# A transformer block on one core: in slots without a tile, the attention's row norm on ScalarE instead of VectorE

## The edit

In slots for which `turns_late` holds, the norm of the unit of slot g - 4 leaves VectorE's program. ScalarE does it as one activation (Identity, with the reciprocal root as scale and an offset as bias), behind its exponentials and the two copies of turned tiles. The offset, minus mean times reciprocal root, is a third instruction of GpSimd's `spread`, made for every unit, so the semaphore of the root (`rs_done`) now counts two a unit, and VectorE's norm in the other 35 slots waits for the second. `residual` and `spread` wait for the norm that last read their buffers, since that may now be on another engine.

```diff
-            def spread(u):
+            def spread(u, v):
 
                 a, n = u.kind, u.buf
                 pool.wait_ge(mv_done[a], u.count())
+                if v:
+                    pool.wait_ge(yn_ready[v.kind], v.count())
                 pool.tensor_tensor(veps[n][:, :], mv[n][:, 1:2], eps[:, 0:1], ALU.add).then_inc(ve_done[a], 1)
                 pool.wait_ge(ve_done[a], u.count())
                 pool.tensor_tensor(rstd[n][:, :], veps[n][:, :], minus_half[:, 0:1], ALU.pow).then_inc(rs_done[a], 1)
+                pool.wait_ge(rs_done[a], 2 * u.count() - 1)
+                pool.tensor_scalar(shift[n][:, :], mv[n][:, 0:1], rstd[n][:, :], -1.0, ALU.mult, ALU.mult).then_inc(rs_done[a], 1)
...
+            def norm(u, v):
+
+                a, n = u.kind, u.buf
+                act.wait_ge(rs_done[a], 2 * u.count())
+                if u.count() > 1:
+                    act.wait_ge(yn_ready[a], u.count() - 1)
+                if v:
+                    act.wait_ge(yT_ready[v.kind], v.count())
+                    act.wait_ge(yg_done[v.kind], v.count())
+                act.activation(yn[n][:, :], res[n][:, :], ACT.Identity, bias=shift[n][:, :], scale=rstd[n][:, :]).then_inc(yn_ready[a], 1)
...
                 if turns_late(g):
                     both_turned(g)
+                    if u := unit_at(g - 4):
+                        norm(u, same_buffers(g - 4))
...
-            def residual(u):
+            def residual(u, v):
 
                 a, n = u.kind, u.buf
                 dve.wait_ge(wo_ready[a], u.count())
+                if v:
+                    dve.wait_ge(yn_ready[v.kind], v.count())
...
-                dve.wait_ge(rs_done[a], u.count())
+                dve.wait_ge(rs_done[a], 2 * u.count())
+                if u.count() > 1:
+                    dve.wait_ge(yn_ready[a], u.count() - 1)
...
-                if u := unit_at(g - 4):
+                if (u := unit_at(g - 4)) and not turns_late(g):
                     norm(u, same_buffers(g - 4))
```

More of the change, by code:

```diff
@@ L463, in build @@
         rstd = [sb(f"rstd{p}", [P, 1]) for p in range(2)]
+        shift = [sb(f"shift{p}", [P, 1]) for p in range(2)]
         carrier = sb("carrier", [P, 1])
@@ L952, in slot @@
                 if u := unit_at(g - 3):
-                    spread(u)
+                    spread(u, same_buffers(g - 3))
                 if (u := unit_at(g - 6)) and u.kind == CROSS:
@@ L1494, in slot @@
                 if u := unit_at(g - 3):
-                    residual(u)
+                    residual(u, same_buffers(g - 3))
                 if (c := routed_at(g, 2)) is not None:
```

## The program it belongs to

```
x = layernorm(x + attn(x, x, x, causal=True), ln1_g, ln1_b)
x = layernorm(x + attn(x, ctx, ctx, causal=False), ln2_g, ln2_b)
x = layernorm(x + moe(x, top 2 of 8 experts), ln3_g, ln3_b)
layernorm(x, g, b) = (x - mean) / sqrt(var + 1e-5) * g + b
```

## The kernel as it stood

| | |
|---|---|
| median of 3 runs | 750.6 us (745.12 to 751.87) |
| profiled execution | 756.12 us, its span 754.3 us |
| granted TensorE clock over the span | 0.907 of full speed |
| TensorE busy | 574.4 us (76%) |
| VectorE busy | 491.6 us (65%) |
| ScalarE busy | 437.6 us (58%) |
| GpSimd busy | 358.9 us (48%) |

### Profiler output for the unedited kernel

The page is one execution under the profiler, slowest core; times in us unless marked ns, Lnnn a source line. Parts: engine busy times, 40 slices in busy tenths (PEclk is TensorE's granted clock), DMA queues, the critical chain, the costliest instruction groups (busy, mean ns, idle before and its releaser), DMA issues. The chain is left out here.

```text
span 754.3 us, 21229 instructions
## 1 busy us (share of the span) xinstructions
PE 574.4 (76%) x7870; PEld 455.7 (60%) x7870; DVE 491.6 (65%) x1345; ACT 437.6 (58%) x814; POOL 358.9 (48%) x564
## 2 busy tenths in 40 slices
PE   2578777866867778997798888867698788777990
PEld 1255555554544557676576676655598677677880
DVE  4288898974998767777887679996632424221253
ACT  1254564543534448998699789867666664444320
POOL 7133334332444843444477356728852573540360
PEclk9998897886996869999799999997999999999995
DMA  4454347474322455554556646634357888988730
GB/s 99 131 186 133 95 122 218 143 258 123 103 61 79 124 178 160 158 165 126 152 169 170 197 128 201 181 93 141 115 172 243 267 283 262 292 257 265 228 101 28
DMA packets 142310, 124.65 MB, mean 165 GB/s; under 512 B 12225, under 2 KB 124625, under 8 KB 142209
## 3 DMA queue, kind: packets, MB, share of 16 engines
q1 hardware_dynamic: 134496, 113.06, 49.9%
q0 software_dynamic: 4176, 8.53, 4.1%
q10 hardware_dynamic: 3536, 1.70, 0.8%
HBM read 86.81 MB, written 38.54 MB: 166 GB/s over the span
## 5 line engine op out<-in xcount | busy, mean ns | idle before, releaser
L1212 DVE TENSOR_REDUCE row_max<-bank 128x16 bf16<-128x1024 f32 x64 | 78.2, 1222 | 44.0 <-PE bank L1627 42.9
L1767 PE MATMUL bank<-w_in,w_hl 128*128 128x128 f32 x704 | 98.9, 284 | 0.0
L1004 ACT ACTIVATE probT<-bank 128x1024 f32<-128x1024 f32 x64 | 65.6, 1024 | 51.9 <-PE bank L1652 50.9
L887 POOL TENSOR_TENSOR prob_lo<-probT,prob_hi 128x384 f16<-128x384 f32 x64 | 66.4, 1038 | 48.7 <-ACT prob_hi L1007 48.4
L1767 PEld LDWEIGHTS bank<-w_in,w_hl 128*128 128x128 f32 x704 | 86.6, 194 | 0.2
L873 POOL TENSOR_TENSOR veps<-mv,eps 128x1 f32<-128x1 f32 x64 | 15.1, 236 | 145.6 <-DVE mv L1250 145.6
L1056 ACT ACTIVATE w_hl<-bank 128x512 f32<-128x512 f32 x88 | 52.6, 598 | 43.9 <-PE bank L1753 43.4
L1753 PE MATMUL bank<-xT,w_in 128*128 128x128 f16 x1056 | 74.5, 221 | 0.0
L896 POOL DMA_INDIRECT xs<-x_hl,pos x60 | 63.6, 1060 | 21.9 <-issue 17.2
L912 POOL DMA_INDIRECT w_hl<-ys,pos x52 | 51.8, 996 | 46.0 <-DMA ys<-w_hl 31.6
L1677 PE MATMUL bank<-consts,o_n 128*128 128x64 f32 x256 | 45.2, 303 | 30.4 <-DVE o_n L1231 26.8
(11 more groups left out here) (182 smaller groups left out, 1547.5 us busy)
## 6 DMA issues: line engine op xcount, KB each, us to landing
w_in<-w_scr SPq DMA_DIRECT2D x96, 512.0 KB, 4.4
q_scr<-q_hl SPq DMA_DIRECT2D x64, 128.0 KB, 2.1
k_scr<-k_hl SPq DMA_DIRECT2D x64, 128.0 KB, 2.7
q_st<-q_scr SPq DMA_DIRECT2D x32, 256.0 KB, 3.1
k_all<-k_scr SPq DMA_DIRECT2D x128, 64.0 KB, 2.5
xs_tile<-xs SPq DMA_DIRECT2D x42, 128.0 KB, 5.0
ys<-w_hl SPq DMA_DIRECT2D x42, 128.0 KB
xs<-xs_tile SPq DMA_DIRECT2D x3, 1472.0 KB, 7.3
```

The lines of the kernel that those rows point to most:

```text
L887: pool.tensor_tensor(p_lo[u.buf][:, h, :], probT[u.buf][:, h, :], p_hi[u.buf][:, h, :], ALU.subtract).then_inc(lo_second[u.kind], 1)
L1004: act.activation(probT[u.buf][:, :, :].rearrange("p h q -> p (h q)"), bank[:, KEYS:KEYS + 2, :].rearrange("p a n -> p (a n)"), ACT.Exp, sc ...
L1212: dve.reduce_max(row_max[u.buf][:, :], bank[:, SC:SC + 2, :].rearrange("p a (h k) -> p (a h) k", k=S), AX.X).then_inc(max_done[a], 1)
L1767: last = pe.matmul(expert_y(x), hid[x.par][:, c, :], w2_t[x.wb][:, c, :], start=False, stop=c == FC - 1, skip_group_check=True)
```

## Timing with the edit

New time over old: 0.9907, so faster.

The changed kernel takes 743.61 us (median of 20 runs, 740.14 to 749.87), the kernel before 751.44 us (20 runs beside them): a ratio of 0.9907, 95% interval [0.9885, 0.993]. That is 7.0 us of the 750.6, where 11.0 were forecast: faster, clear of noise and inside the range, but just short of the 1% from which the prediction counted a kernel as faster. By its own bands the result is "same", to which it gave 0.32. The profiled execution took 743.54 us, its span 741.8.

What follows compares the result with a forecast made beforehand. Most of the 29 slots were taken as bound by VectorE, others by TensorE, DMA or GpSimd. The sum 5.0 + 4.4 + 3.0 - 1.4 = 11.0 us off 750.6 gave 739.6 us, range 731 to 752.

Steps and rivals of the forecast that it cites:

- third rival: Slots 27 to 31 keep their 7.6 us because ScalarE waits for GpSimd's root and offset: 743.8 us, chance 0.12.
- VectorE's own slots: Slots 4 to 15: nine norms ahead of ready row maxima give 3.8 us; interference there is a wash, -0.3.
- TensorE's slots: Slots 4 to 15: in four slots bounded by TensorE, max_diag ends 0.2 to 0.5 us sooner, 1.5 us gained.
- a shorter VectorE tail gives nothing there: In slots bounded by TensorE, less VectorE time gains nothing; only an earlier max_diag does.
- Slots 16 to 20: Middle part: no gain, since the chain of transfers keeps its length.
- Slots 21 to 26: All VectorE's own: six norms 2.5 us, a root wait 0.61 and interference 1.3, together 4.4 us gained.
- interference term: Slots 21 to 26: VectorE and GpSimd holding each other up costs 3.3 us before, 2.0 after, 1.3 gained.
- nothing in the two slots of the routing: Within slots 21 to 26: no interference after the change in two slots, where GpSimd's work is over or late.
- second rival: GpSimd's multiply starts 0.2 to 0.7 us into nearly every slot, interference grows: 751.1 to 754.3 us, chance 0.10.
- Slots 27 to 31: GpSimd's slots: scatters start 4.1 us sooner, three further rounds lengthen by 0.4 each, about 3.0 us gained.
- Behind: After slots 27 to 31: VectorE's norms wait for the offset in five slots at 0.28 us, 1.4 us lost.
- first rival: TensorE takes VectorE's place, half of the nine and six norms give nothing: 744.2 us, chance 0.20.

Runs made afterwards that it cites:

- dummy_norm: The changed kernel plus one unused VectorE instruction of the norm's size ahead of the row maximum in slots 4 to 15: 0.9953 of the kernel before.
- offset_only: GpSimd makes the offset for every unit, but every norm stays on VectorE, which waits for it: 1.008 of the kernel before.
- changed_again: The changed kernel itself run and traced once more, with no edit: 0.9906 of the kernel before.
- scalar_to27: The changed kernel with ScalarE's norm in slots 4 to 27 only, VectorE norming in 28 to 32, offset still for all: 0.9896 of the kernel before.
- offset_where_used: The changed kernel, but GpSimd makes the offset only for the 29 units that ScalarE norms: 0.9823 of the kernel before.
- before_hold: The kernel before plus one wait: in slots 4 to 26 GpSimd's multiply starts only when VectorE's max_diag has ended: 0.9864 of the kernel before.
- norm_behind_maxima: The kernel before with VectorE's norm behind the row maximum and max_diag in slots 4 to 32: 0.9859 of the kernel before.

## Looking back

### Why the prediction was right, and where it was off

The time, 743.6 against 739.6, is in the range, and the sign is right. That alone proves little: the range was 21 us wide, and the measured time is nearest to the third rival's 743.8 and just outside the forecast's own 733 to 743.5. Of the sum's five stages two fell short by 2 to 4 us each, and the first gave 0.7 to 3.6 us more; that these stood against each other is luck.

**VectorE's own slots: right in size, by two errors against each other.** The nine slots 5, 7 to 11 and 13 to 15 gave 3.6 and 2.4 us in the two traces, where 3.8 less 0.3 stood (9 x 0.416 is 3.7). The interference in them was no wash: it fell by 1.1 us (3.7 to 2.5). That leaves 2.5 and 1.3 us for the norms' 3.7; ahead of slots 9 and 14 row maxima now wait 0.9 and 0.7 us for scores, and didn't before. dummy_norm took back 3.5 us, not all of it here.

**TensorE's slots: mis-sized, and one step wrong.** The prediction put 1.5 us on four slots (the nine and the four are thirteen in a stage of twelve; the fourth can only be slot 16, in the next stage). Slots 4, 6 and 12 alone gave 4.9 and 3.3 us. What failed is "a shorter VectorE tail gives nothing there". In slot 6 of before TensorE stood idle for 1.65 us and then made `scores_T` in 2.88 us at a granted clock of 0.50, and the next row maximum waited 0.34 us for scores, VectorE's tail having ended just ahead of them. In the changed kernel `scores_T` took 1.68 us at 1.00, the row maximum waited for nothing, and VectorE's tail counted in full: the 0.34, the norm's 0.35 with its 0.56 of waiting for the root, and 0.2 of interference make 1.5 of the 1.6 us by which the slot is shorter. The clock alone is worth no more than the waits ahead of slots 5, 7 and 13, 0.32, 0.34 and 0.58 us. offset_only agrees. There the norm is on VectorE, and `scores_T` of slot 6 ran at 1.00 too (a window as above):

```profile
69.61:71.29 1.68, 1.68 (x37) 0.96 (x38) 1.62 (x5) 0.00 (x0) 0.00 (x0) 1.00 0.66 194
```

Yet the slot took 6.74 us, against 6.80 before, the norm's wait having grown from 0.56 to 0.93 us with the offset. But without the clock the tail counts for nothing: at 0.50 in slot 4 of dummy_norm the next row maximum waits 1.99 us for scores, and at 0.75 in slot 6 of changed_again (2.20 us for `scores_T`, the slot 6.08) 1.04. Why `scores_T` comes at one level or the other stays open: in slot 6 of offset_only it came at 1.00 behind 2.24 us of idle time, in before at 0.50 behind 1.65.

**Slots 16 to 20: right.** They wait for transfers whatever VectorE does.

**Slots 21 to 26: the interference term failed.** The 3.3 us of before were right (3.2). Of the 2.0 left behind it 3.0 remained: slots 23 and 24 pay 1.0 each, the worst start time, at 0.70 us. So 1.3 became 0.2. And "nothing in the two slots of the routing" was wrong: GpSimd's later work now stands beside the routing's small instructions, whose chain in slot 25 took 4.68 instead of 3.95 us (first to last). Slots 23 and 25 gained nothing. The second rival described the mechanism, and had its place wrong: not in nearly every slot, but in 11 and 12 (0.74 us each), 23 and 24. Elsewhere the cost moved from max_diag (1088 to 754 ns over slots 4 to 26) to prob_lo (843 to 1087).

**Slots 27 to 31: the step failed that let three rounds follow the first scatter.** It came 3.1 us sooner behind the positions (1.42 us instead of 4.51). But GpSimd then waited 2.84 us for the next variance, and its round took 10.7 us instead of 7.6: what the early start gave was gone at once. And the next two rounds grew from 7.7 and 8.0 to 9.3 and 8.9 us, by more than the 0.4 assumed: GpSimd's work now stood beside max_diag, its veps and root took 1.0 us more in slot 29, and VectorE's interference in slots 27 to 32 rose from 1.2 to 3.8 us, a term that wasn't in the sum. With the norm on VectorE (scalar_to27) the same two rounds took 8.0 and 8.4 us. The third rival forecast this outcome, no gain in these slots; its cause, the offset with the high halves behind it, is seen (3.24 us of ScalarE's waiting above), but scalar_to27 doesn't show that it costs time.

**Behind: right.** Slots 59 to 62 grew by 0.34 to 0.36 us each, 1.4 together, and offset_where_used gave 1.2 of it back. The 1.4 of the sum were five slots at 0.28; slot 46 paid nothing that two traces agree on (-0.3 and +0.6). The prices were taken a little low: the norm is 0.50 us on ScalarE where 0.40 was taken and 0.47 was the upper end; the offset 0.26 and a hop, about 0.35 instead of 0.28.

**The first rival: little of it.** Row maxima wait 7.7 us more for scores than before, but 5.4 of that stands ahead of slots 17 to 21, where transfers are late. Ahead of slots 5, 10 and 23, where the rival was to show, they wait 0.03 us at most.

What the prediction had in hand and didn't use: it wrote down 10.4 us of interference, and weighed only how the change would shift it. before_hold shows that this was a prize as large as the change's own, and norm_behind_maxima that the kernel gains as much with no instruction taken from VectorE. How the change's own 7 us part into VectorE's time, start times and TensorE's clock is shown only roughly.

### What to carry to other kernels

Where two engines hold each other up, look first at when the one that has time to spare starts: a wait on the idle engine, placed so that the busy engine's instruction is issued first, cost nothing here that the runs show and gave about as much as moving 29 instructions. Work moved to another engine changes start times downstream; follow those into the next slots before adding up the instructions saved. An earlier start is worth only what the next wait behind it leaves over.

### What the hardware showed that was not expected

TensorE's clock made slots of one kind differ by more than most edits: `scores_T` took 2.88 us at 0.50 and 1.68 at 1.00, in the same kernel (dummy_norm, slots 4 and 6, 7.22 and 5.48 us long).

The hold is not only by order of issue. The Trainium skill, page "SBUF — State Buffer", section "Who interferes with whom", lets the instruction that issues first block the other; slot 23 of before_hold agrees (0.97 us for the multiply behind prob_lo's start, 0.46 alone). In slot 29 of the changed kernel max_diag was issued at 236.71, during a scatter and 0.28 us ahead of GpSimd's prob_lo, and yet it took 1.75 us while that prob_lo took its bare 0.92. So there the measurement decides: GpSimd's instruction went first. Slots 27 and 30 show it again, prob_lo at 1.92 and max_diag at 2.05 us, both begun in a round's last scatter. The scatter by itself was not in the way: in slot 27 of the kernel before VectorE's prob_lo starts at 237.63, inside a scatter with another scatter behind it, and takes its bare 0.82 us. Small ones are held as well: veps took 0.65 and the root 1.05 us in slot 29 of the changed kernel, beside max_diag and VectorE's prob_lo.
